# More probability blocks transposed by transfers, in two halves, and output work placed slot by slot

### What is the reference?

```python
h = jnp.maximum(_layernorm(x), 0.0)
qkv = (h @ w_qkv).reshape(b, n, 3, H, hd).transpose(2, 0, 3, 1, 4)
attn = jnp.einsum('bhnd,bhmd->bhnm', q, k) * hd ** -0.5
attn = jnp.where(adj == 0, -jnp.inf, attn)
attn = softmax(attn)
o = jnp.einsum('bhnm,bhmd->bhnd', attn, v).transpose(0, 2, 1, 3).reshape(b, n, d)
o = o @ w_proj + b_proj
out = x + o + (_layernorm(o) * ln_gamma + ln_beta)
```

### Which lines change?

The number of blocks that go by transfer is no longer 10 everywhere but 11 in slots 0 to 12, 10 in slots 21 to 25 (where the rows of the next image are transposed by transfers too) and 12 in the others. GpSimd computes the low half in two instructions, and each has its own transfer. `finish` moves from four slots after the projection (slots 2, 3, 4, 6, 8, 11, 12, 14) to a table of slots, and the stores with it.

```diff
-TURNED = 10
+TURNED = 12
+ROWS_TURNED_AT = range(21, 26)
+OUTPUTS_AT = range(13)
+FINISH_AT = {2: 0, 4: 1, 6: 2, 7: 3, 10: 4, 12: 5, 13: 6, 14: 7}
-STORE_AT = {4: 0, 5: 1, 6: 2, 8: 3, 10: 4, 13: 5, 14: 6, 16: 7}
+STORE_AT = {3: 0, 5: 1, 7: 2, 8: 3, 11: 4, 13: 5, 14: 6, 15: 7}
+def parts_of(g):
+    turned = TURNED - (2 if g % SLOTS in ROWS_TURNED_AT else 1 if g % SLOTS in OUTPUTS_AT else 0)
+    return (0, (turned + 1) // 2), ((turned + 1) // 2, turned)
...
             def turn_probs(g):
-                sp.wait_ge(p_split, g + 1)
...
-                sp.dma_start(pt[:, n % 2, a, 0:TURNED].rearrange("p t e n -> p (t e) n"),
-                             p_half[:, a].rearrange("p t e n -> p (t e n)"), transpose=True).then_inc(p_turned[a], 16)
+                for part, (i, z) in enumerate(parts_of(g)):
+                    sp.wait_ge(p_split, 2 * g + part + 1)
+                    sp.dma_start(pt[:, n % 2, a, i:z].rearrange("p t e n -> p (t e) n"),
+                                 p_half[:, a, i:z].rearrange("p t e n -> p (t e n)"), transpose=True).then_inc(p_turned[a], 16)
...
-                for i in range(BLOCKS - TURNED):
-                    last = nc.tensor.transpose(ps_t[:, i, :], blocks[g % 2][:, TURNED + i, :], ident[:])
+                turned = parts_of(g)[1][1]
+                for i in range(BLOCKS - turned):
+                    last = nc.tensor.transpose(ps_t[:, i, :], blocks[g % 2][:, turned + i, :], ident[:])
...
             def low_probs(g):
                 pool.wait_ge(p_high, g + 1)
-                since(pool, p_turned[g % 2], 16 * (g // 2))
-                nc.gpsimd.tensor_tensor(p_half[:, g % 2, :, 1, :], blocks[g % 2][:, 0:TURNED, :],
-                                        p_half[:, g % 2, :, 0, :], ALU.subtract).then_inc(p_split, 1)
+                since(pool, p_turned[g % 2], 32 * (g // 2))
+                for i, z in parts_of(g):
+                    nc.gpsimd.tensor_tensor(p_half[:, g % 2, i:z, 1, :], blocks[g % 2][:, i:z, :],
+                                            p_half[:, g % 2, i:z, 0, :], ALU.subtract).then_inc(p_split, 1)
...
-                    if four_ago:
-                        finish(b + four_ago[1], four_ago[0])
+                    if s in FINISH_AT and not first:
+                        finish(b - 1, FINISH_AT[s])
```

More of the change, by code:

```diff
@@ L465, in values @@
                     for a in range(2):
-                        pe.wait_ge(p_turned[a], 16 * (n + 1))
+                        pe.wait_ge(p_turned[a], 32 * (n + 1))
                     since(pe, o_scaled, n)
@@ L606, in low_transposed @@
                 c, a = g // 2 % 2, g % 2
+                turned = parts_of(g)[1][1]
                 dve.wait_ge(pt_high, g + 1)
-                nc.vector.tensor_tensor(pt[:, c, a, TURNED:BLOCKS, 1, :], ps_t[:, 0:BLOCKS - TURNED, :],
-                                        pt[:, c, a, TURNED:BLOCKS, 0, :], ALU.subtract).then_inc(pt_ready, 1)
+                nc.vector.tensor_tensor(pt[:, c, a, turned:BLOCKS, 1, :], ps_t[:, 0:BLOCKS - turned, :],
+                                        pt[:, c, a, turned:BLOCKS, 0, :], ALU.subtract).then_inc(pt_ready, 1)
             def grow_max(g):
@@ L863, in copy_transposed @@
                 act.wait_ge(transposed, g + 1)
-                nc.scalar.activation(pt[:, n % 2, a, TURNED:BLOCKS, 0, :], ps_t[:, 0:BLOCKS - TURNED, :],
+                turned = parts_of(g)[1][1]
+                nc.scalar.activation(pt[:, n % 2, a, turned:BLOCKS, 0, :], ps_t[:, 0:BLOCKS - turned, :],
                                      ACT.Copy).then_inc(pt_high, 1)
@@ L874, in high_probs @@
                 act.wait_ge(exp_ready, 2 * g + 2)
-                since(act, p_turned[g % 2], 16 * (g // 2))
-                nc.scalar.activation(p_half[:, g % 2, :, 0, :], blocks[g % 2][:, 0:TURNED, :], ACT.Copy).then_inc(p_high, 1)
+                since(act, p_turned[g % 2], 32 * (g // 2))
+                turned = parts_of(g)[1][1]
+                nc.scalar.activation(p_half[:, g % 2, 0:turned, 0, :], blocks[g % 2][:, 0:turned, :], ACT.Copy).then_inc(p_high, 1)
             def high_heads(n):
@@ L887, in exponential @@
                 act.wait_ge(max_grown[h], g + 1)
-                since(act, p_split, g - 1)
+                since(act, p_split, 2 * (g - 1))
                 if h:
@@ L1037, in batch @@
                     g = b * SLOTS + s
-                    prior, two_ago, four_ago = (proj_ago(s, slots, first, last) for slots in (1, 2, 4))
+                    prior, two_ago = proj_ago(s, 1, first, last), proj_ago(s, 2, first, last)
                     if g:
```

### Where does the old version spend its time?

The page is one execution under the profiler, slowest core; times in us unless marked ns, Lnnn a source line. Parts: engine busy times, 40 slices in busy tenths (PEclk is TensorE's granted clock), DMA queues, the critical chain, the costliest instruction groups (busy, mean ns, idle before and its releaser), DMA issues.

```text
span 3310.9 us, 81692 instructions
## 1 busy us (share of the span) xinstructions
PE 3224.7 (97%) x29218; PEld 1967.0 (59%) x29218; DVE 2667.1 (81%) x5034; ACT 2743.1 (83%) x4486; POOL 2537.9 (77%) x2295
## 2 busy tenths in 40 slices
PE   5899999999999999999999999999999999999997
PEld 3565666656566565665656566565665656656554
DVE  6778878787887878878788887878878788787876
ACT  5798988879788798888979888798888979888784
POOL 6468869697786968869697796977869688696975
PEclk9999999999999999999999999999999999999998
DMA  6587778888788887788978788787788877888764
GB/s 184 111 158 163 151 147 175 157 166 154 154 168 150 166 161 161 157 153 167 164 162 154 147 170 160 164 159 153 162 153 169 162 160 153 155 168 162 166 127 105
DMA packets 1586817, 519.94 MB, mean 157 GB/s; under 512 B 1502064, under 2 KB 1534832, under 8 KB 1586416
## 3 DMA queue, kind: packets, MB, share of 16 engines
q1 hardware_dynamic: 1586416, 514.73, 78.8%
HBM read 109.84 MB, written 37.75 MB: 45 GB/s over the span
## 4 chain that ended last, share of the span: by engine, by line
PE 84%; POOL 6%; issue 3%; DMA 2%; DVE 2%; ACT 1%; SPq 1%; POOLq 0%; DVEq 0%; ACTq 0%
PE ps_f L495 34%; PE ps_o L477 20%; PE ps_s L449 20%; PE ps_t L458 11%; POOL p_half L1014 3%; DMA pt<-p_half 2%; POOL norm_t L1030 1%; POOL xt L983 1%; SPq L361 1%; POOL xt L1033 1%; DVE ps_s L623 1%; ACT p_half L876 0%; PE ps_s L495 0%; POOL ot_lo L1002 0%; ACT probs_even L891 0%
## 5 line engine op out<-in xcount | busy, mean ns | idle before, releaser
L623 DVE CUSTOM_DVE_ANT_0 ps_s<-ps_s,mask,score_scale 128x1024 f32<-128x1024 f32 x1024 | 1278.7, 1291 | 309.6 <-PE ps_s L449 306.9
L1014 POOL TENSOR_TENSOR p_half<-probs_even,p_half 128x1280 f16<-128x1280 f32 x256 | 670.1, 2618 | 400.4 <-ACT p_half L876 397.4
L1014 POOL TENSOR_TENSOR p_half<-w_stage,p_half 128x1280 f16<-128x1280 f32 x256 | 672.0, 2625 | 278.0 <-ACT p_half L876 277.9
L477 PE MATMUL ps_o<-pt,v 128*64 128x256 f16 x12288 | 772.8, 275 | 24.1 <-DMA pt<-p_half 12.3
L864 ACT ACTIVATE pt<-ps_t 128x768 f16<-128x768 f32 x512 | 414.5, 810 | 421.9 <-PE ps_t L458 420.8
L477 PEld LDWEIGHTS ps_o<-pt,v 128*64 128x64 f16 x12288 | 636.4, 110 | 214.0 <-issue 193.7
L495 PE MATMUL ps_f<-ht,w_hi 128*128 128x512 f16 x2024 | 644.5, 380 | 0.0
L891 ACT ACTIVATE probs_even<-ps_s,grown_max 128x1024 f32<-128x1024 f32 x512 | 565.8, 1109 | 23.6 <-ACT grown_max L870 1.4
L891 ACT ACTIVATE w_stage<-ps_s,grown_max 128x1024 f32<-128x1024 f32 x512 | 565.8, 1109 | 22.2 <-issue 1.4
L608 DVE TENSOR_TENSOR pt<-ps_t,pt 128x768 f16<-128x768 f32 x512 | 485.0, 947 | 0.8 <-ACT pt L864 0.8
L449 PE MATMUL ps_s<-k_hi,q_lo 64*128 64x512 f16 x2048 | 396.7, 384 | 28.6 <-ACT probs_even L891 19.5
(11 more groups left out here) (120 smaller groups left out, 4970.2 us busy)
## 6 DMA issues: line engine op xcount, KB each, us to landing
w_stage<-in_x SPq DMA_DIRECT2D x128, 256.0 KB, 3.1
inv_b<-inv_rows SPq DMA_DIRECT2D x512, 64.0 KB, 2.7
xt<-in_x SPq DMA_DIRECT2D x124, 256.0 KB, 3.0
out<-xt SPq DMA_DIRECT2D x120, 256.0 KB, 3.1
pt<-p_half SPq DMA_TRANSPOSE x512, 5.0
pt<-in_adj SPq DMA_DIRECT2D x2, 2048.0 KB, 17.7
inv_rows<-inv_turned SPq DMA_DIRECT2D x256, 16.0 KB
w_stage<-in_L_gnn_w_qkv SPq DMA_DIRECT2D x4, 768.0 KB, 8.1
```

The costliest lines, as they stand in the source:

```text
L477: last = nc.tensor.matmul(to[h * HD:(h + 1) * HD], v[:, w // 2, ve, t, col:col + HD], pt[:, c % 2, :, h * TILES + t, pe_, :], start=(t == ...
L623: nc.vector.tensor_tensor_reduce(ps_s[:, h, :], ps_s[:, h, :], mask[:, j, :], score_scale[:], HUGE, ALU.add, ALU.min, neg_max[:, h:h + 1]) ...
L1014: nc.gpsimd.tensor_tensor(p_half[:, g % 2, :, 1, :], blocks[g % 2][:, 0:TURNED, :], p_half[:, g % 2, :, 0, :], ALU.subtract).then_inc(p_sp ...
```

### How fast was the old version?

| | |
|---|---|
| median of 3 | 3310.62 us (3310.26 to 3313.21) |
| the profiled execution | 3313.06 us, span 3310.9 us |
| mean granted TensorE clock | 0.993 of full speed |
| busy: PE, PEld | 3224.7 us (97%), 1967.0 us (59%) |
| busy: DVE, ACT, POOL | 2667.1 us (81%), 2743.1 us (83%), 2537.9 us (77%) |
| transfers of the main queue | 78.8% of 16 engines' span |
| L876 ACT, high half of 10 blocks | 1.27 us |
| L864 ACT, copy of 6 transposed blocks | 0.81 us |
| L608 DVE, low half of 6 transposed blocks | 0.95 us |
| L1030 and L1033 POOL, `finish` | 1.27 and 1.28 us |
| L361 transfer, 20 half-blocks, issue to landing | 5.0 us |

### What was expected?

TensorE was taken to bound the steady state; of its 88.6 us saving, 1.4 us (slots 0 to 16), 0.4 (17 to 20) and 1.6 (26 to 31) per image survive, 56 us in all: 3254 us, range 3226 to 3292.

### Did it help?

Slower: a run takes 1.7% more time than it did.

The changed kernel took 3364.44 us (median of 4, 3363.56 to 3370.51) against 3310.44 us: ratio 1.0167, 95% interval 1.0149 to 1.0184. It is 54 us slower, outside the predicted range of 3226 to 3292 us; the case in which the prediction let the kernel end slower had said about 3360.

The account below looks back on a forecast made before the run.

Parts of the forecast that it names:

- the case in which the prediction let the kernel end slower: GpSimd cannot use half its 6.5 idle us in slots 0 to 16: 111 us there, about 3360 us; slower, chance 0.11.
- TensorE's saving: On TensorE, 41 transposes fewer per image at 0.135 us each: 88.6 us over 16 images, all on the path.
- half of the gain in slots 0 to 16 would survive: Slots 0 to 16: GpSimd at 107.8 us against TensorE's 103.2; 1.4 of 2.8 us per image still gained.
- the 2 us an image that were to be gained in the other slots: Outside slots 0 to 16: 0.4 us in slots 17 to 20 and 1.6 us in slots 26 to 31.
- A hiding that a sum cannot use: Slots 0 to 16: starting each transfer at its half hides some of GpSimd's lag; 1.4 of 2.8 us survives.
- Slots 17 to 20: ScalarE has 24.68 of 25 us busy there; about 0.4 of 1.1 us gain per image survives.
- its copies would trade about evenly: Slots 17 to 20: ScalarE trades copies about evenly, with about 0.4 of 1.1 us surviving.
- Slots 26 to 31: These slots were to keep their whole gain of 1.6 us per image.
- The rivals: Explanations tested after the result: transfers limit by number or amount, or finish's new slots made the loss; no chance given.

### Why was the prediction wrong?

**The main cause.** The extra blocks moved from TensorE to GpSimd made GpSimd's list longer than TensorE's pace in slots 0 to 16 of an image, where it also does the output work (an engine's list is the instructions that it works through in order). These slots took 111.4 us instead of 106.9, and GpSimd, busy for 108.0 of 111.3 us, waited there for no other engine. With ten blocks in every slot and the rest of the change kept, the kernel took 3298.8 us instead of 3364.4, and these slots 106.5; with all blocks kept and GpSimd's addition of beta cut to one column, it took 3274.1. The same cut in the kernel before was worth 7 us.

**TensorE's saving was there, and sized too high.** 41 transposes fewer per image at 0.135 us were to be worth 88.6 us. Undisturbed slots measured 6.12 us with 11 blocks and 6.01 with 12, after 6.23: 0.11 us a block, 41 x 0.11 = 4.5 us per image and 72 us in 16 images. TensorE's busy time fell by 65 us. The 0.135 us was the length of six transposes divided by six; in the timeline six take 0.87 us, five 0.77 and four 0.66, so one less saves 0.11 us. This is an error of a fifth in one term and not what turned the sign.

**The step that failed: that half of the gain in slots 0 to 16 would survive.** The prediction put GpSimd's busy time there at 107.8 us, TensorE's at 103.2, and let the slots end 1.4 us sooner than before, at about 104.6 us, because GpSimd had 6.5 of 106 us idle and earlier transfers would hide part of the lag. Its 107.8 us was right: 108.0 us were measured, after 99.3. But 107.8 us of work goes neither into 104.6 us nor into the 106 us of before, unless GpSimd falls behind by the rest, and it can fall behind little, as TensorE needs the blocks of a slot two slots later. So the sum itself spoke for a loss of about 2 us in these slots.

The rest came from the 6.5 us of idle time, which was not room. In 106.3 us of the kernel before GpSimd waited for another engine for only 2.4 us; the other 4.5 us or so were short gaps between instructions of its own list, and in the changed kernel, where it waited for nobody, 3.3 us of such gaps were still there. So its list before was about 103.9 us long, 0.3 us more than TensorE's new pace of 103.6 us (13 slots at 6.12 and four at 6.01) before any work was added. What was added can be estimated: the low halves of slots 31 and 0 to 15, which are worked on in slots 0 to 16, have 21 blocks more, 5.1 us at 0.24 us a block, and a second instruction costs 1.41 + 1.41 - 2.62 = 0.2 us, 17 times about 3.3 us. That makes 112.3 us. (With halves but ten blocks everywhere the list was 106.4 us less 0.9 us of waits, 105.5 us; with 5.1 us for the blocks that makes 110.6.) Measured were 111.3 us.

**The case in which it would end slower.** The prediction gave this a chance of 0.11, with 111 us for slots 0 to 16 and about 3360 us in all, and 111.3 and 3364 us came. The number was met by luck. GpSimd was to lose idle time by waiting for ScalarE's halves, and it waited for them not once; and the 2 us an image that were to be gained in the other slots were 0.3 us (0.9 gained less 0.6 lost).

**A hiding that a sum cannot use.** The prediction let early transfers of the first half hide part of the lag. They do help: with one whole transfer a slot the kernel took 3378.7 us, 14 us more, because TensorE waited 99.3 us for transfers instead of 67.6. But a shorter way to the end takes a fixed lag off once; it does not shorten a list that outgrows the pace in slot after slot: with the halves slots 0 to 16 took 111.4 us, without them 110.1. The Trainium skill says of this helpful side (Perfetto Trace Analysis, DMA Optimizations): splitting transfers may let some start sooner, and the whole may end sooner if the DMA engines are generally idle. The runs agree with the gain, at a DMA share of 0.87 in slots 0 to 12, which is not generally idle.

**Slots 17 to 20.** 0.4 us was to be gained, and 0.6 us was lost (25.0 to 25.6 us). ScalarE was busy for 24.68 of 25 us before and is for 25.03 of 25.61 after, and waits for no other engine there in either kernel: it had no room. That its copies would trade about evenly was right (2.08 us a slot before, 2.07 with 12 blocks), but a list that is full does not get shorter by an even trade, so TensorE's gain had to go. With GpSimd's addition of beta cut these slots still took 25.6 us. With every slot at TensorE's pace (13 at 6.12, 14 at 6.01, 5 at 6.23) an image would take 194.85 us; in that run it took 198.70. Of the 3.85 us, 1.6 lie in slots 17 to 20, and 1.6 in slots 15 and 16 (6.68 and 6.99 us for 6.01), where GpSimd still waited for nobody and ScalarE waited 2.1 us for it.

**Slots 26 to 31.** 1.6 us was forecast, 0.9 us came: a block was worth 0.11 us, and a slot transposes the blocks of the slot before: slot 26 still handles the 10 of slot 25, and the sixth gain falls in slot 0.

**The rivals.** Transfers, more numerous and fuller, were not the limit: with the same transfers and a lighter GpSimd, slots 0 to 12 ran at TensorE's pace at a DMA share of 0.93. Nor was the new place of the output work: put back, the kernel took 3364.9 us. Nor did the other engines' instructions become slower: VectorE's masking of the scores took 1.29 us and ScalarE's exponential 1.11 us, before and after.

**Why the trade is poor.** On TensorE a block costs 0.11 us, and on VectorE 0.13 us (its low half of six blocks takes 0.95 us, of four 0.68); GpSimd needs 0.24 us for the low half of the same block, and next to TensorE it was the engine with the least room in these slots. The Trainium skill advises VectorE rather than GpSimd for elementwise work on a tile, as GpSimd is about twice as slow for two inputs (GPSIMD Engine Reference, Engine selection). Here the ratio is 0.24 to 0.13, that is 1.8, with VectorE reading one input from TensorE's accumulators.

### What carries over to other kernels?

Before work is moved to another engine, take its room from its waits in that very stretch, not from one minus its busy share: an engine that waits for nobody is full, here GpSimd at 97% (108.0 of 111.3 us) and ScalarE at 98% (25.03 of 25.61 us). Add the new work to the length of its list over the whole stretch and compare it with the pace of the bounding engine; earlier starts and other places inside the stretch shifted the lag here, and only a shorter list removed it. When one limit is lifted, read which engine is next: here it was ScalarE, in slots 17 to 20.

### What did the runs show of the hardware?

GpSimd's subtraction of 640 elements per partition took 1.40 to 1.47 us and one of 1280 took 2.62 us, so splitting one costs only 0.2 to 0.3 us. Transposing transfers of 20 blocks of 128x128 fp16 landed after 5.0 us and halves of 10 after 3.6 us (medians), so a half takes far more than half the time, and it still paid. The DMA engines could be busy for a share of 1.00 in slots 26 to 31 with TensorE at its full pace.
